# Every second x load issued from ScalarE's queue instead of SyncE's, in the first layernorm of a transformer block on eight cores

## What was changed

In both loops the loads of blocks 1, 3, 5 and 7 are issued in ScalarE's instruction stream (`dma2`), with their waits; those of blocks 0, 2, 4 and 6 stay on SyncE. The load stands at the top of the loop body, so in the statistics loop a ScalarE load comes behind the four ScalarE operations of the block before. Buffers, waits' values and arithmetic are the same.

```diff
@@ statistics loop
         relTs = [0, 0]
         for tb in range(8):
             xs = xstage2_[tb % 2]
-            b.wait("sync", "V", relVs[tb % 2])
-            b.wait("sync", "T", relTs[tb % 2])
-            dd = b.dma(xs[:, :, :], x_src[:, :, tb * 512:(tb + 1) * 512])
+            q = "sync" if tb % 2 == 0 else "scalar"
+            b.wait(q, "V", relVs[tb % 2])
+            b.wait(q, "T", relTs[tb % 2])
+            dd = (b.dma if tb % 2 == 0 else b.dma2)(
+                xs[:, :, :], x_src[:, :, tb * 512:(tb + 1) * 512])
```

## What the kernel has to compute

```python
x = L0_attn_x                                  # (4, 4096, 1024) f32
# polymax(a) = (a**2 + 1)/1000 for a > 0, (1 - 0.01*a)/1000 for -100 <= a <= 0
x = x + attn(layernorm(x))   # qkv = x @ W_attn, 16 heads, causal, polymax for softmax, @ W_proj
x = x + ffn(layernorm(x))    # gelu((x @ U1) @ V1 + b1) @ U2 @ V2 + b2
def _layernorm(x, axis=-1, eps=1e-5):
    m = jnp.mean(x, axis=axis, keepdims=True)
    v = jnp.var(x, axis=axis, keepdims=True)
    return (x - m) / jnp.sqrt(v + eps)
```

## Where the time went without the edit

| what | value |
|---|---|
| time, median of 2 runs | 2088.84 us (2073.07 and 2104.61) |
| profiled execution: time, span | 2074.46 us, 2072.9 us |
| core spans | 2062.5 to 2072.9 us |
| busy: PE, DVE, ACT | 62%, 61%, 37% of the span |
| 44 to 57 us (one statistics block): DVE, PE, ACT busy | 7.76, 5.78, 2.66 of 13 us |
| 160 to 183 us (two normalize blocks): DVE, PE, ACT busy | 18.93, 6.87, 0.00 of 23 us |
| wait of DVE for an x load, 0 to 235 us | 17.3 us once in the statistics loop, 13.8 us once in the normalize loop |

### Profiler output for the unedited kernel

The page is one execution under the profiler, slowest core; times in us unless marked ns, Lnnn a source line. Parts: engine busy times, 40 slices in busy tenths (PEclk is TensorE's granted clock), DMA queues, the critical chain, the costliest instruction groups (busy, mean ns, idle before and its releaser), DMA issues.

```text
span 2072.9 us, 22664 instructions; the slowest of 8 cores (2062.5 to 2072.9 us)
## 1 busy us (share of the span) xinstructions
PE 1292.7 (62%) x6880; PEld 467.4 (23%) x6880; DVE 1258.5 (61%) x2171; ACT 760.9 (37%) x1074; POOL 0.2 (0%) x4
## 2 busy tenths in 40 slices
PE   3423295578667777676764947667774551468886
PEld 0001042243222221111111423322221220023332
DVE  4557433334889999998995323588996233344422
ACT  1100000001677877777772000367775000043333
POOL 0000000000000000000000000000000000000000
PEclk8665597899556667777776979755666775579998
DMA  5535202200000000000002020000001543001111
GB/s 167 162 122 188 96 3 79 81 2 1 1 1 1 1 1 1 1 1 0 1 1 81 6 76 1 1 1 1 1 1 32 172 141 102 0 0 41 41 41 41
DMA packets 37590, 87.68 MB, mean 42 GB/s; under 512 B 2145, under 2 KB 7522, under 8 KB 37474
## 3 DMA queue, kind: packets, MB, share of 16 engines
q1 hardware_dynamic: 30754, 75.75, 11.2%
q10 hardware_dynamic: 6720, 10.49, 1.7%
HBM read 77.85 MB, written 8.39 MB: 42 GB/s over the span
## 4 chain that ended last, share of the span: by engine, by line
PE 41%; DVE 27%; issue 17%; DMA 9%; ACT 4%; DVEq 1%; SPq 0%; ACTq 0%
DVE poolD L768 15%; PE ps L803 5%; DMA poolD<-W_attn 5%; PE ps L734 4%; PE ps L1135 3%; PE ps L940 3%; PE ps L1041 3%; PE ps L615 3%; PE ps L925 3%; PE ps L635 3%; PE ps L657 3%; PE ps L1155 3%; ACT poolD L755 2%; DVE poolD L781 2%; DMA poolD<-W_proj 2%
## 5 line engine op out<-in xcount | busy, mean ns | idle before, releaser
L755 ACT ACTIVATE poolD<-ps 128x1024 bf16<-128x1024 f32 (+3 forms) x640 | 561.0, 901 | 823.8 <-PE ps L734 648.6
L768 DVE SCALAR_TENSOR_TENSOR poolD<-poolD 128x1024 bf16<-128x1024 bf16 (+3 forms) x640 | 647.0, 1057 | 44.9 <-ACT poolD L755 23.3
L803 PE MATMUL ps<-poolD,poolA 128*64 128x512 bf16 (+3 forms) x1280 | 312.5, 473 | 226.3 <-DVE poolD L768 116.0
L734 PE MATMUL ps<-poolB,poolA 64*128 64x512 bf16 (+3 forms) x1280 | 287.6, 476 | 33.8 <-ACT poolD L760 16.4
L803 PEld LDWEIGHTS ps<-poolD,poolA 128*64 128x64 bf16 x1280 | 94.1, 120 | 419.8 <-issue 419.8
L1147 ACT ACTIVATE poolC<-ps,sb_b1s 128x512 bf16<-128x512 f32 x128 | 87.9, 687 | 114.7 <-PE ps L1135 75.2
L760 ACT ACTIVATE poolD<-ps,consts 128x256 bf16<-128x256 f32 x256 | 124.1, 485 | 0.0
L734 PEld LDWEIGHTS ps<-poolB,poolA 64*128 64x128 bf16 x1280 | 65.3, 102 | 239.7 <-issue 238.5
L811 PE MATMUL ps<-poolD,poolA 128*64 128x128 bf16 x512 | 86.4, 305 | 0.0
L615 PE MATMUL ps<-poolC,poolD 128*128 128x512 bf16 x256 | 58.0, 391 | 40.8 <-DVE poolD L594 40.8
L1041 PE MATMUL ps<-poolC,poolD 128*128 128x512 bf16 x256 | 58.2, 392 | 39.6 <-DVE poolD L983 39.6
(11 more groups left out here) (100 smaller groups left out, 1145.1 us busy)
## 6 DMA issues: line engine op xcount, KB each, us to landing
poolD<-W_attn SPq DMA_DIRECT2D x40, 512.0 KB, 3.9
poolD<-x_t SPq DMA_DIRECT2D x8, 2048.0 KB, 10.2
poolA<-x_t SPq DMA_DIRECT2D x8, 2048.0 KB, 10.0
poolC<-x_own_t SPq DMA_DIRECT2D x8, 1024.0 KB, 5.2
y<-poolC SPq DMA_DIRECT2D x4, 2048.0 KB, 6.8
poolD<-W_proj SPq DMA_DIRECT2D x8, 512.0 KB, 3.9
poolD<-U ACTq DMA_DIRECT2D x5, 512.0 KB, 4.6
poolC<-U ACTq DMA_DIRECT2D x5, 512.0 KB, 4.5
```

The lines of the kernel that those rows point to most:

```text
L734: e.matmul(o, l, r, skip_group_check=True, start=True, stop=True, tile_position=tp),
L755: e.activation(o, i, AF.Relu), inc="S")
L768: e.scalar_tensor_tensor(o, i, 0.01, i, ALU.add, ALU.mult),
L803: e.matmul(o, l, r, skip_group_check=True, start=st, stop=True, tile_position=tp),
```

## A guess before measuring

The prediction took VectorE's waits for odd statistics loads, their prefetch lost, to lie all on the path. Stalls +54, start -4 and normalize loop +3 made 53 us over 2073 us: 2126 us, range 2106 to 2144 us.

## Measured

The kernel now needs 1.6% more time.

| | before | after |
|---|---|---|
| median of all runs | 2102.57 us (10 runs) | 2119.37 us (12 runs) |
| ratio after / before | | 1.0163, interval 1.0119 to 1.0207 |
| profiled execution's span, slowest core | 2072.9 us | 2113.8 us |
| mean span of the eight cores | 2067.5 us | 2107.3 us |

Some executions fall into a slower state, in which the cores of one die show a lower granted clock; the ratio leaves these out, the medians hold them, so the difference of the medians (0.8%) is not the effect. The kernel became 1.6% slower, about 34 us. In the two profiled executions the mean core span grew by 39.8 us.

The account below looks back on a forecast made before the run.

Parts of the forecast that it names:

- All four odd blocks stall: Statistics loop: blocks 1, 3, 5 and 7 each stall VectorE, 4 x 13.5 = 54 us, all on the path.
- 13.5 us for each stall: Statistics loop: each odd load takes 14 to 15 us to land, less 0.7 us between activation and cast.
- The shared load: Statistics loop: an odd load beside the half-finished even load takes 14 to 15 us from issue to landing, alone 10.2 us.
- The load was taken to leave when the Exp activation ends: Statistics loop: block 1's load comes behind block 0's last activation, ending at 31.7 us; first cast at 32.40 us.
- 4 us back at the start: Statistics loop's start: block 0's load, now alone, lands in about 10 instead of 14.1 us, saving 4 us.
- 3 us more for the normalize loop's first pair: Normalize loop: the first pair may share the engines more evenly, its first load ending near 17 instead of 13.58 us.
- The rival: The two queues do not hinder each other: each odd block stalls 9.5 us, time 2107 us; within 2% given 20%.

## Afterwards

### Why the prediction was right, and what it had too large

It forecast a slower kernel, 2126 us in a range of 2106 to 2144 us. The measured median is 2119.37 us, the ratio 1.0163; the forecast was +53 us, the spans show +39.8 us and the ratio about +34 us. It held a slowdown of more than 2% for the likeliest outcome (78%); the measured 1.6% lies under that, with an interval (1.2 to 2.1%) that just reaches it.

**Main cause.** A DMA issued by ScalarE takes its place in ScalarE's instruction order. In the statistics loop the load of each odd block stands at the top of its loop body, behind the ScalarE operations of the block before. Block 1's load left at 27.83 us instead of 4.73 us, and blocks 3, 5 and 7 likewise lost the lead that they had (before, block 3's load left 17.5 us ahead of its first cast). VectorE waited 45.0 us for four loads on the slowest core, 40.1 us on average over the cores, where it had waited for none. Two runs show that it is this and not the queue: with the same two queues but each load issued one block earlier in program order the kernel took 1.0023 of the time before (interval 0.9992 to 1.0055), and with all loads on SyncE's queue but the odd ones held back to the same moment it took 1.0176 (1.0131 to 1.0221). The 34 us of the runs and the 40 us of the profiled spans do not contradict each other: 39.8 us is 1.9%, inside the ratio's interval, and the profiled execution of the kernel before, 2074.46 us, was near the fastest of its runs.

**All four odd blocks stall: right.** The chain of waits holds exactly these four loads.

**13.5 us for each stall: too large, and the step that was mis-sized.** The four stalls were 12.5, 13.1, 11.8 and 7.5 us on the slowest core, and 10.0 us on average over all cores and blocks. Three things made the difference, worth about 1.4, 1.6 and 0.6 us of the 3.5 us:

- Block 7's load has no even load beside it, since the loop ends. It landed in 8.77 us. The forecast gave all four the shared time.
- The shared load was taken as 14 to 15 us. It took 13.0 to 14.4 us on the slowest core, but 12.1 us on average over the cores, and 10.5 to 11.2 us on cores 0, 3, 4 and 6 for most of them. That sharing stretches it was right: with all loads on one queue and the odd ones held back, VectorE waited 42.9 us for them, and 33.3 us when each even load was held back as well, so that none ran beside an odd one.
- The load was taken to leave when the Exp activation ends. It left when Exp started (both at 27.83 us), 0.6 us earlier: the wait is the landing time less about 1.3 us, not less 0.7 us.

**4 us back at the start: right in sign, 2.7 us in size.** Block 0's load, alone, landed in 10.89 instead of 14.10 us. This is a by-product of the late second load, not a gain of the second queue: with all loads on SyncE's queue and block 1's held back, the wait at the start was 14.1 us, as in the changed kernel (13.8 us), and with both first loads issued at once on two queues the wait was 18.7 us, longer than the 16.5 us before.

**3 us more for the normalize loop's first pair: about right, 2.1 us.** With the normalize loop alone on two queues it was 6.5 us, 18.1 against 11.5 us, and the time 1.0025 of that before. The size came out right only because two effects partly cancelled. Sharing cost more than forecast: with the same late statistics loads but the normalize loop on one queue, the wait was 9.4 us, so the second queue adds 4.2 us in the changed kernel. There the first load of the pair landed after 13.4 us and the second after 14.4 us; on one queue it was 9.2 and 14.1 us. Against that, the late loads themselves made this wait 2.1 us shorter than the 11.5 us of before. The cores then reach the loop spread over some 10 us (155 to 166 us) instead of 4 us (121 to 125 us); whether that is the reason is not shown.

The Trainium skill, "DMA: Bandwidth & Descriptors", section "Issuing engines are not separate DMA queues", says that DMAs started by different engines run on the same 16 DMA engines and interleave, and that spreading them saves only the sequencer's time to start them. The runs agree: issuing costs SyncE 0.37 to 0.58 us a load, and the late load that has an even load beside it takes 13.0 to 14.7 us on either queue (slowest cores). Its section "Queues, rings and completion order" says that a DMA engine takes turns between the queue rows that have work; the normalize loop's first pair, whose first load slowed from 13.6 us on one queue to 17.6 us on two (slowest cores), fits this, though no run here shows the turns themselves.

**The rival,** in which the two queues do not hinder each other and each odd block stalls 9.5 us, gave 2107 us. The average stall came near it (10.0 us), but not for its reason: the even loads in flight beside the odd ones do cost, 9.6 us in all where this was measured, with all loads on one queue.

### What to carry to other kernels

Before moving a load to a computing engine's queue, look where the DMA stands in that engine's program order: it leaves no earlier than the start of the operation before it, and a loop that issues "this block's" load at its top has lost its prefetch. If it must move, issue it as soon as its buffer is free, ahead of the engine's next operations; here that took the loss from 1.6% to 0.2%. A second queue can save only time spent on issuing, and here that was 0.4 to 0.6 us for a load of about 10 us. Where the next work needs the first of two loads, two queues can even delay it: with only the normalize loop changed, VectorE waited 18.1 us for it instead of 11.5 us.

### What the runs showed of the hardware

- ScalarE issued the DMA as its Exp activation started, in all four blocks (both at 27.83 us; 65.99 and 65.98; 105.11; 143.60): the DMA behind it in program order did not wait for Exp's end, 0.6 us later. It did come after Ln, which ended at 27.79 us and for which the kernel makes Exp wait.
- Two 2 MB loads issued together on one queue do not share evenly: in the normalize loop they landed after 11.4 and 16.5 us (means over the cores, kernel before). On two queues it was 17.9 and 19.0 us with only this loop changed. With the cores spread over 10 us, it was 9.2 and 14.1 us on one queue and 13.4 and 14.4 us on two.
- A 2 MB load with nothing else of its core in flight took 8.5 to 10.95 us.
- TensorE's granted clock was 0.50 to 0.56 in the stalls, in which TensorE did nothing (0.50 is its 1.2 GHz level), and 0.63 to 0.75 in the work between them. Before, it was 0.62 to 0.76 in the blocks from 31 to 122 us. VectorE's waits for TensorE inside the blocks stayed at 8.0 us, so this cost nothing that shows.
